# A graph network: a quarter of one edge pass's rows gathered one stage earlier, and the scan's input kept in PSUM

### What is the reference?

```python
edge_index = jnp.stack([src, dst])
x = _layernorm(x + _L0_gnn_ref(x, ...))   # weighted sums over edges
x = _layernorm(x + _L1_gnn_ref(x, ...))   # attention over edges, and the state space
x = _layernorm(x + _L2_gnn_ref(x, ...))   # means over edges
x = _layernorm(x + _L3_gnn_ref(x, ...))   # two attentions over edges

# in _L1_gnn_ref, NH = 4 heads of FOUT = 64
proj = (x @ gat_w.T).reshape(n, NH, FOUT)
s_src = jnp.sum(proj * gat_a_src, -1)
s_tgt = jnp.sum(proj * gat_a_tgt, -1)
e = jax.nn.leaky_relu(s_src[src] + s_tgt[tgt], 0.2)
exp_e = jnp.exp(e - jnp.max(e))
denom = jax.ops.segment_sum(exp_e, tgt, num_segments=n)
attn = exp_e / (denom[tgt] + 1e-16)
agg = jax.ops.segment_sum(proj[src] * attn[:, :, None], tgt, num_segments=n)
...
# in _mamba
dA = jnp.exp(dt[:, :, None] * A)
dBx = (dt * xc)[:, :, None] * Bm[:, None, :]
def step(h, t):
    dA_t, dBx_t, C_t = t
    h = dA_t * h + dBx_t
    return (h, h @ C_t)
_, y = lax.scan(step, jnp.zeros((xc.shape[1], D_STATE), xs.dtype), (dA, dBx, Cm))
```

### What does the change do?

Once the scatter is done, GpSimd now loads the record list, picks the indices of every fourth batch, gathers those rows into one of two buffers (26 rounds of eight gathers) and stores each round in one piece to `ready` in device memory. In the second pass the fourth buffer of each round is filled by one transfer from `ready`, issued by ScalarE; GpSimd gathers the other three. In the state-space stage the product `dB` lies in two PSUM banks; B and C have one bank each instead of two, so TensorE spreads B for the next state ahead of the current state's sums, and C behind them.

```diff
-def edge_pass(..., bias=None, side=None):
+def edge_pass(..., bias=None, side=None, ready=None):
...
+        live = DEEP if ready is None else DEEP - 1
+        each = [16 * B] * live + [16] * (DEEP - live)
...
-                def stage_index(k, batch):
+                def stage_index(k, batch, round):
+                    if ready is not None and k % DEEP == DEEP - 1:
+                        act.dma_start(g[:, DEEP - 1, :, :], ready[round, :, :, :]).then_inc(got[DEEP - 1], 16)
+                        return
                     act.activation(stage[:, k % DEEP, :], e.index[:, bass.ts(batch, B)], ACT.Copy).then_inc(staged, 1)
...
                 with pool.Fori(0, NB // DEEP) as it:
-                    for k in range(DEEP):
-                        pool.wait_ge(staged, it * DEEP + (k + 1))
+                    for k in range(live):
+                        pool.wait_ge(staged, it * live + (k + 1))
...
-def mamba(nc, c, seq, w, out, e_dst, by_dst):
+def mamba(nc, c, seq, w, out, e_dst, by_dst, table, ready):
...
-        dB, h = st.sb("dB", [P, KD, TS]), st.sb("h", [P, KD, TS])
+        h = st.sb("h", [P, KD, TS])
...
-        pB, pC = ([st.ps(f"p{x}{i}", [P, 512]) for i in range(2)] for x in "BC")
+        pB, pC = (st.ps(f"p{x}", [P, 512]) for x in "BC")
+        dB = [st.ps(f"dB{i}", [P, 512]) for i in range(2)]
...
                 scatter.run(pool)
 
+                pool.dma_start(raw[:, :, :], by_dst.rearrange("(p c) w -> p c w", p=P)).then_inc(raw_got, 16)
+                pool.wait_ge(raw_got, 16)
+                records = raw[:, 0:CH, :].rearrange("p (i k j) w -> p i k j w", k=DEEP, j=B)
+                pool.tensor_copy(early[:, :, :], records[:, :, DEEP - 1, :, 0]).then_inc(picked, 1)
+                pool.wait_ge(picked, 1)
+                def keep(i):
+                    pool.wait_ge(early_got[i % 2], 16 * B * (i // 2 + 1))
+                    pool.dma_start(ready[i, :, :, :], rows_early[:, i % 2, :, :]).then_inc(early_kept[i % 2], 16)
+
+                for i in range(rounds):
+                    if i >= 2:
+                        pool.wait_ge(early_kept[i % 2], 16 * (i // 2))
+                    for j in range(B):
+                        pool.indirect_dma_start(out=rows_early[:, i % 2, j, :], out_offset=None, in_=table,
+                                                in_offset=bass.IndirectOffsetOnAxis(ap=early[:, i, j:j + 1], axis=0)).then_inc(early_got[i % 2], 16)
+                    if i:
+                        keep(i - 1)
+                keep(rounds - 1)
...
                 def chunk(i, par, first, prepares):
                     for n in range(NSTATE):
                         g = step_of(i, n)
-                        ahead = n + 1 < NSTATE or prepares
+                        last = n + 1 == NSTATE
+                        ahead = not last or prepares
                         if ahead:
...
+                            pe.wait_ge(state.sem, state_at(g - 1, "dB1"))
...
+                            spread_b_of((n + 1) % NSTATE, 1 - par if last else par)
                         if n == 0 and not first:
                             output(i - 1)
+                        add_state(g, n)
+                        if ahead:
+                            spread_c_of((n + 1) % NSTATE, 1 - par if last else par)
                         if prepares:
...
-                            prepare(i + 1, 1 - par, n)
-                        add_state(g, n)
+                            prepare(i + 1, 1 - par, n + 1)
...
-                        dve.tensor_tensor(dB[:, k, :], dtx[:, par, k, :], pB[n % 2][:, 0:TS], ALU.mult).then_inc(state.sem, 1)
+                        dve.tensor_tensor(dB[k][:, 0:TS], dtx[:, par, k, :], pB[:, 0:TS], ALU.mult).then_inc(state.sem, 1)
...
-        mamba(nc, c, seq, l1, y_seq, e, by_dst)
+        ready = nc.dram_tensor("ready", (NB // DEEP, P, B, D + HEADS), F32).ap()
+        mamba(nc, c, seq, l1, y_seq, e, by_dst, tab1, ready)
...
-        edge_pass(nc, c, "pass1", e, tab1, acc, heads=HEADS, edtab=edtab, top=top)
+        edge_pass(nc, c, "pass1", e, tab1, acc, heads=HEADS, edtab=edtab, top=top, ready=ready)
```

More of the change, by code:

```diff
@@ L589, in _, with edge_pass @@
                 link(dve.tensor_copy(e.weight[:, 0:CH], raw[:, 0:CH, 2]))
-def edge_pass(nc, c, name, e, table, acc, heads=0, weighted=False, edtab=None, top=None, own=None, bias=None, side=None):
+def edge_pass(nc, c, name, e, table, acc, heads=0, weighted=False, edtab=None, top=None, own=None, bias=None, side=None, ready=None):
     gw = D + heads
@@ L678, in messages @@
                     else:
-                        act.wait_ge(got[k], landed(s, k, 16 * B))
+                        act.wait_ge(got[k], landed(s, k, each[k]))
                     for j in range(B):
@@ L685, in messages, with slot @@
                         last.then_inc(msg_set, 1)
-                def slot(k, s, first=False, ahead=True):
+                def slot(k, s, round, first=False, ahead=True):
                     if ahead:
                         buffer_free(s)
-                        stage_index(k + 3, s + 3)
+                        stage_index(k + 3, s + 3, round)
                     if not direct:
@@ L695, in _ @@
                 for k in range(DEEP):
-                    stage_index(k, k)
-                slot(0, 0, first=True, ahead=False)
+                    stage_index(k, k, 0)
+                slot(0, 0, 0, first=True, ahead=False)
                 for k in range(1, DEEP):
-                    slot(k, k, first=k == 1)
+                    slot(k, k, 0, first=k == 1)
                 with act.Fori(1, NB // DEEP - 1) as it:
                     for k in range(DEEP):
-                        slot(k, it * DEEP + k)
+                        slot(k, it * DEEP + k, it)
                         if side is not None and k == 0:
@@ L707, in _ @@
                 for k in range(DEEP):
-                    slot(k, NB - DEEP + k, ahead=k == 0)
+                    slot(k, NB - DEEP + k, last_it, ahead=k == 0)
                     if side is not None and k == 0:
@@ L736, in sums @@
                     if direct:
-                        pe.wait_ge(got[k], landed(batch, k, 16 * B))
+                        pe.wait_ge(got[k], landed(batch, k, each[k]))
                     for j in range(B):
@@ L816, in slot @@
                             dve.wait_ge(w_set, s)
-                        dve.wait_ge(got[k], landed(s, k, 16 * B))
+                        dve.wait_ge(got[k], landed(s, k, each[k]))
                         terms(k, s)
@@ L1177, in mamba @@
         pW = [st.ps(f"pW{i}", [P, 512]) for i in range(2)]
-        pB, pC = ([st.ps(f"p{x}{i}", [P, 512]) for i in range(2)] for x in "BC")
+        pB, pC = (st.ps(f"p{x}", [P, 512]) for x in "BC")
+        dB = [st.ps(f"dB{i}", [P, 512]) for i in range(2)]
         pY = [st.ps(f"pY{i}", [P, 512]) for i in range(2)]
-        (wts, setup, r_got, turned, projected, bc_made, dt_made, spread, dA_set, y_made, o_made, o_set, o_kept, out_free) = (
-            st.sem(x) for x in ("wts", "setup", "r_got", "turned", "projected", "bc_made", "dt_made", "spread", "dA_set",
+        (wts, setup, r_got, turned, projected, bc_made, dt_made, spread_b, spread_c, dA_set, y_made, o_made, o_set, o_kept, out_free) = (
+            st.sem(x) for x in ("wts", "setup", "r_got", "turned", "projected", "bc_made", "dt_made", "spread_b", "spread_c", "dA_set",
                                 "y_made", "o_made", "o_set", "o_kept", "out_free"))
@@ L1189, in mamba @@
         scatter = Scatter(st, e_dst, e_dst.weight, by_dst)
+        rounds = NB // DEEP
+        raw = st.sb("raw", [P, CH + 1, LW])
+        early = st.sb("early", [P, rounds, B], I32)
+        rows_early = st.sb("rows_early", [P, 2, B, D + HEADS])
+        raw_got, picked = st.sem("raw_got"), st.sem("picked")
+        early_got, early_kept = ([st.sem(f"early_{x}{i}") for i in range(2)] for x in ("got", "kept"))
         def step_of(i, n):
@@ L1240, in _, with spread_b_of, spread_c_of @@
                 scatter.run(pool)
+                pool.dma_start(raw[:, :, :], by_dst.rearrange("(p c) w -> p c w", p=P)).then_inc(raw_got, 16)
[15 more added lines that the diff above has]
+                keep(rounds - 1)
+                for k in range(2):
+                    pool.wait_ge(early_kept[k], 16 * (rounds // 2))
             @block.tensor
             def _(pe):
-                def spread_state(g, n, par):
-                    for i, bank in enumerate((pB, pC)):
-                        pe.matmul(bank[n % 2][:, 0:TS], sel[:, i * NSTATE + n, :], terms[:, par, :], start=True, stop=True).then_inc(spread, 1)
+                def spread_b_of(n, par):
+                    pe.matmul(pB[:, 0:TS], sel[:, n, :], terms[:, par, :], start=True, stop=True).then_inc(spread_b, 1)
+                def spread_c_of(n, par):
+                    pe.matmul(pC[:, 0:TS], sel[:, NSTATE + n, :], terms[:, par, :], start=True, stop=True).then_inc(spread_c, 1)
                 def add_state(g, n):
```

(29 more changed lines are left out.)

### What does the profiler show before the change?

The page is one execution under the profiler, slowest core; times in us unless marked ns, Lnnn a source line. Parts: engine busy times, 40 slices in busy tenths (PEclk is TensorE's granted clock), DMA queues, the critical chain, the costliest instruction groups (busy, mean ns, idle before and its releaser), DMA issues. The chain is left out here.

```text
span 8894.2 us, 111313 instructions
## 1 busy us (share of the span) xinstructions
PE 5242.0 (59%) x16913; PEld 3436.4 (39%) x16914; DVE 5854.0 (66%) x11818; ACT 3438.4 (39%) x10745; POOL 5951.3 (67%) x5944
## 2 busy tenths in 40 slices
PE   0023165556567667577765656666657777577775
PEld 0021144444223223344444534444444444344443
DVE  9989644445799999666666854444356666655555
ACT  0001033333344444588872210000148888433333
POOL 4777777776788888677771127777347777377774
PEclk9999977777777777777777878778777777777776
DMA  1021133334100000354451013333325555344444
GB/s 31 1 24 34 55 105 104 105 104 110 30 10 14 9 10 9 108 132 132 132 126 32 25 47 104 105 105 105 60 80 132 132 132 133 80 130 130 131 130 109
DMA packets 383968, 731.14 MB, mean 82 GB/s; under 512 B 137089, under 2 KB 205074, under 8 KB 383186
## 3 DMA queue, kind: packets, MB, share of 16 engines
q0 software_dynamic: 254432, 564.71, 25.0%
q1 hardware_dynamic: 129394, 164.96, 6.6%
HBM read 672.47 MB, written 56.81 MB: 82 GB/s over the span
## 5 line engine op out<-in xcount | busy, mean ns | idle before, releaser
L721 POOL DMA_INDIRECT pass_g<-tab,pass_stage x3328 | 3214.9, 966 | 1186.1 <-issue 1012.3
L742 PE MATMUL pass_agg<-pass_msg,pass_oh 128*128 128x260 f32 (+2 forms) x6656 | 2540.0, 548 | 810.0 <-ACT pass_msg L683 527.7
L804 DVE TENSOR_TENSOR acc<-acc,pass_agg 128x260 f32 (+2 forms) x4160 | 1762.9, 424 | 1567.2 <-PE pass_agg L742 1132.4
L742 PEld LDWEIGHTS pass_agg<-pass_msg,pass_oh 128*128 128x128 f32 x6656 | 1724.6, 275 | 1496.0 <-issue 525.4
L683 ACT ACTIVATE pass_msg<-pass_g,pass_msg 128x64 f32<-128x64 f32 (+1 forms) x7488 | 1958.2, 357 | 10.1
L161 POOL DMA_INDIRECT by_dst<-mamba_spay,mamba_sidx x782 | 1021.3, 1306 | 255.3 <-issue 227.9
L721 POOL DMA_INDIRECT pass_g<-table,pass_stage x832 | 789.0, 948 | 269.4 <-issue 253.4
L199 POOL DMA_INDIRECT by_src<-place_spay,place_sidx x782 | 752.4, 962 | 310.7 <-issue 236.9
L742 PE MATMUL pass_agg<-pass_g,pass_oh 128*128 128x258 f32 x1664 | 568.5, 515 | 412.9 <-DMA pass_g<-tab,pass_stage 378.4
L730 PE MATMUL pass_ed<-pass_edb,pass_ohT 128*128 x2520 | 340.9, 185 | 767.5 <-issue 659.7
L1253 PE MATMUL mamba_pY<-mamba_hC,ident 128*128 128x448 f32 x896 | 539.3, 738 | 351.3 <-DVE mamba_hC L1543 351.2
(11 more groups left out here) (318 smaller groups left out, 6265.9 us busy)
## 6 DMA issues: line engine op xcount, KB each, us to landing
pass_row<-local_rows SPq DMA_DIRECT2D x318, 256.0 KB, 3.6
pass_g<-tab,pass_stage POOLq DMA_INDIRECT x3328
pass_g<-table,pass_stage POOLq DMA_INDIRECT x832
tab<-acc SPq DMA_DIRECT2D x14, 910.0 KB, 4.2
by_src<-place_spay,place_sidx POOLq DMA_INDIRECT x782, 2.1
by_dst<-mamba_spay,mamba_sidx POOLq DMA_INDIRECT x782
tab<-acc SPq DMA_DIRECT2D x7, 899.5 KB
place_x_in<-in_x_dram SPq DMA_DIRECT2D x7, 896.0 KB, 5.2
```

The costliest lines, as they stand in the source:

```text
L721: pool.indirect_dma_start(out=g[:, k, j, 0:gw], out_offset=None, in_=table, in_offset=bass.IndirectOffsetOnAxis(ap=stage[:, k, j:j + 1], a ...
L742: pe.matmul(p_agg[j % 4][:, 0:mw], oh[:, k, j, :], msg[:, k % MD, j, 0:mw], start=True, stop=True).then_inc(agg, 1)
L804: dve.tensor_tensor(acc[:, tid, 0:mw], acc[:, tid, 0:mw], p_agg[j % 4][:, 0:mw], ALU.add).then_inc(added, 1)
```

### How long did it take before?

| what | value |
|---|---|
| time, median of three | 8880.17 us |
| profiled execution: its time, its span | 8895.95 us, 8894.2 us |
| VectorE busy | 5854.0 us (66%) |
| GpSimd busy | 5951.3 us (67%) |
| TensorE matmul busy | 5242.0 us (59%) |
| ScalarE busy | 3438.4 us (39%) |

### What did the forecast say?

It took VectorE's cycle to bound the second pass and GpSimd to run the moved gathers behind its scatter: 430 - 20 - 100 - 20 = 290 us longer, about 9170 us, 8 times in 10 between 9010 and 9310.

### Did it help?

Slower: a run takes 1.8% more time than it did.

The changed kernel takes 9044.63 us (median; 9040.94 to 9049.64), beside it the kernel before 8879.83 us: a ratio of 1.0185, interval 1.0169 to 1.0201. It is slower by 164.8 us. The profiled execution after has a span of 9039.2 us, 145.0 us more than that of before, whose profiled execution was itself 16 us above its median.

A forecast was written before the change was run, and what follows sets the result against it.

The forecast's parts named there:

- The second pass is bounded by VectorE's own cycle: Second pass: VectorE stays near 9.8 us a batch, so the pass loses some 20 us instead of 264.
- The early gathers and stores run one behind the other: Behind the scatter: 26 rounds of 16.2 us are 420 us, plus 10 us to load the records.
- 20 us of slack: End of the state-space stage: GpSimd works almost to the end, so only 20 us come off the added time.
- The product in PSUM returns about 100 of the 266 us: State-space scatter: VectorE's traffic seems to cost GpSimd 266 us; one scan operand in PSUM gives 100 us back.
- the PSUM term: State-space scatter: the 100 us counted as given back because the scan reads one operand from PSUM.
- the added work: Behind the scatter on GpSimd: early gathers, their stores and loading the records, 430 us in all.

### Why was the prediction right in its direction, and which term was mis-sized?

The change made the kernel slower by 164.8 us (8879.83 to 9044.63) because it took work from GpSimd in a stage where VectorE's own cycle is nearly as long, and gave it to GpSimd in a stage that GpSimd then ended. The 208 gathers, with 26 stores of 1040 KB, ran on GpSimd one behind the other after its scatter: from 3374.5 us to the next stage's start at 3779.9, that is 405 us, while VectorE had been done at 3638.8 and waited 141 us. The second pass, freed of a quarter of its gathers, became only 24 us shorter. With the early gathers and stores left out and only the PSUM part of the change kept, the kernel took 8926.37 us, 49.3 more than the 8877.07 us that the kernel before took beside it; so the larger part of the loss, some 115 us, is the gathers'.

The forecast was 9170 us, between 9010 and 9310, slower: the measured 9044.63 lies within, near its lower end. The sum was 290 us and the loss 165: it lies in the range because the range is wide, not because the sum was close. Point by point:

- *The second pass is bounded by VectorE's own cycle, so it gains about 20 us and not 264.* The gain came out so: the pass went from 1076.9 to 1053.1 us, the median batch from 9.90 to 9.77. With three of VectorE's dependent steps per batch left out of the changed kernel (some 0.23 us each, 70 us in all), the pass fell by another 74 us and the kernel by 79, so VectorE's cycle is what bounds it after the change. Before, VectorE did not bound it alone, which the forecast missed: GpSimd gathered without a pause at 1.26 us each, 10.0 us a batch, and at the end of the pass VectorE waited 14.3 us for its rows. These waits are gone after, and they are more than half of the 24 us.
- *The early gathers and stores run one behind the other and the two buffers hide no store: 430 us.* The mechanism held, the size was near: 405 us. From the first early gather at 3383.5 us to the end of the stage a round took (3779.9 - 3383.5) / 26 = 15.2 us, against 16.2 forecast, with an idle wait of about 4.1 us for the store. With four buffers instead of two the wait was gone, most rounds took 10.6 to 10.9 us, and the kernel took 8956.09 us, 86 less than the change. "Double-buffer for performance", as the Trainium skill ("Trainium Kernel Development and Optimization", Best Practices) has it, did not bring overlap here: a round reused the buffer whose store was issued just before it.
- *GpSimd has 20 us of slack at the end of the stage.* From the scatter's end to the start of the next stage it had 3604.2 - 3573.0 = 31 us.
- *The product in PSUM returns about 100 of the 266 us that VectorE's traffic seemed to cost the scatter, as many other operations still read two operands from SBUF.* This is the step that failed, in size. The scatter ended 198 us earlier (3573.0 to 3374.5). The scans, two per state, were the main source of the delay: a scatter issued some 0.2 us behind a scan's start took 1.69 us before and 0.95 after. Count what each scatter took beyond 0.96 us to the VectorE operation that ran 0.15 us after its start, from 2345 us on: before, 147 of 259 us lay beside scans, after, none of 86. With the product alone put back in SBUF, the scatter's mean rose from 1079 to 1275 ns, its end moved 166 us later, and the kernel took 9206.33 us. The other 32 us stayed with the product in SBUF; there the single banks of B and C and TensorE's new order are what is left of the change, and how they make it is not shown. The Trainium skill ("SBUF — State Buffer", Who interferes with whom) says that a VectorE instruction with two SBUF inputs contends with a GpSimd instruction that reads SBUF, and that one with at most one such input, outside the 2-port modes, does not; taking the scatter, whose offsets lie in SBUF, as such an instruction, the 1.69 us with both arrays in SBUF, 1.82 with the product put back there and 0.95 with it in PSUM agree.
- *Not foreseen: VectorE itself ends the state-space stage later.* With one bank for C and TensorE's new order the product with C waits 52 us in all, against 0.4 before, and VectorE's stage ended 3638.8 - 3595.1 = 44 us later. Behind GpSimd this was hidden; with the gathers left out the second pass started 42 us later than before, which is most of the 49.3 us.

Put together with the measured terms, 405 - 31 - 198 - 24 = 152 us; the profiled spans differ by 145 us, the medians by 165. The forecast sum was 290. Nearly all of the difference is the PSUM term, 98 us too small, and the added work, 25 too large.

### What carries over to other kernels?

Ahead of moving work from one stage to another, read in each which wait ends last: an engine that issues without a pause can stand beside another whose cycle is nearly as long (10.0 us a batch for GpSimd's gathers and 9.8 for VectorE's cycle here), and relieving it then gives back only the difference, while in the stage that takes the work every microsecond behind its end counts. A double buffer hides a store only if the buffer that is refilled next is not the one whose store was just issued. Where GpSimd issues transfers beside VectorE, putting one of an operation's two operands in PSUM can speed GpSimd up; count the PSUM banks that it takes from others, as their new waits may cost the other engine more than is seen while it is hidden.

### What did the runs show of the hardware that was not expected?

An indirect transfer of GpSimd, 0.96 us in most rows, took 1.82 us when it was issued 0.08 us behind a scan with both arrays in SBUF, and 0.95 to 0.98 us in all 48 cases where it was issued within 0.35 us behind a scan with one of them in PSUM. Over 782 transfers the place of this one operand made 166 us. Other VectorE operations with two operands in SBUF delay it as well: in the changed kernel a scatter issued 0.09 us behind such an elementwise product (`TENSOR_TENSOR`, 128x896) took 1.83 us. The scan itself did not become slower with an operand from PSUM (1137 ns before, 1133 after), and the product written to PSUM took 629 ns against 616.
